# Second feed-forward: its layer norm and the output stores taken into one block

## The chip, the cores and the metric

The kernel runs on one core of one Trainium2 chip. The metric is the device time of one execution in microseconds (us); a time given for a kernel is the median of its runs. A profile shows one execution; its "span" runs from the first to the last instruction.

## The reference, cut to what matters

Two transformer layers on an activation `x` of 4 batches x 512 tokens x 256 channels, all in float32. Only the last line is touched by the change:

```
x = x + L0_attn(layernorm(x), ...)      # gated delta rule, 32 heads
x = x + L0_ffn(layernorm(x), ...)       # 1024 inner channels
x = x + L1_attn(layernorm(x), ...)      # grouped attention
x = x + L1_ffn(layernorm(x), ...)       # 704 inner channels, integer weights

def layernorm(x):  (x - mean) / sqrt(var + 1e-5)      # over the 256 channels
def L1_ffn(x):     silu(x @ Wg.T) * (x @ Wu.T) @ Wd.T   # W = (wq - 128) * scale
```

## The kernel before, in words

`x` lives in SBUF from the first load to the last store, tokens on partitions: 16 tiles of 128 tokens x 256 channels, CH = 4 tiles to a batch (B = 4 batches, T = 512 tokens). `xnT` holds the normalised activation turned round, channels on partitions, in CK = 2 halves of 128 channels. There are 8 PSUM banks of 128 x 512 floats.

A stage of the kernel is a block: each engine has a program of its own, the programs meet by semaphores, and all engines wait for each other at a block's end. `program` (L1971) calls the stages in turn. After the attention come three blocks:

1. **The norm** (`norm_phase`, L1296, with the programs of `layer_norm`, L47). For each batch VectorE (DVE) takes statistics (four BATCH_NORM_STATS2, L65, four aggregates, L69, and the sum with epsilon, L72), GpSimd (POOL) raises that to the power -0.5 (L96), VectorE normalises four tiles (L79), TensorE (PE) turns them with eight 128 x 128 transposes (L106) and ScalarE (ACT) copies the two banks into `xnT` (L115). VectorE takes the statistics of batch b+1 ahead of normalising batch b.
2. **The feed-forward** (`ffn`, L1306). The 704 inner channels are padded to 6 tiles of 128 (`FF2`). For tile i of a batch TensorE computes the gate (4 matmul records of 512 columns, L1329), the up projection (the same, L1335) and then the down projection of tile i-1 (8 records of 256 columns, L1344) into the four banks Y; gate and up have two banks each, used in turn by i % 2. ScalarE applies silu to the gate (L1369), VectorE multiplies by up (L1386) and, after the last tile of a batch, adds the four Y banks to `x` (L1392). Batch 0 is written out, batches 1 to 3 are a hardware loop (`Fori`).
3. **The stores** (L2010 to L2015). SyncE (SP) issues one DMA of 512 KB for each batch and waits for all four.

The order on an engine is the order of its program. Here is the one on TensorE:

```
for i in range(tiles):
    gate_up(blk, i, first)      # waits silu_done, hid_ready of tile i-2
    if i:
        down(blk, i - 1, first) # waits hid_ready of tile i-1
down(blk, tiles - 1, first)
```

Of the kernel before, what the change touches and what calls it, by code (L numbers as in the profile page):

```python
# [12 lines left out]
FP32 = mybir.dt.float32  # L13
BF16 = mybir.dt.bfloat16
INT32 = mybir.dt.int32
ALU = mybir.AluOpType
ACT = mybir.ActivationFunctionType
AX = mybir.AxisListType

P = 128  # L20
B, T, C = 4, 512, 256
TILES = B * T // P
CH = T // P
CK = C // P
# [12 lines left out]
LN_EPS, RMS_EPS, NORM_EPS = 1e-5, 1e-6, 1e-12  # L37
# [1130 lines left out]
FF2 = -(-DIM2 // P)  # L1168
# [124 lines left out]
                store(a)  # L1293


def norm_phase(nc, sem, banks, keep, use):  # L1296
    with ExitStack() as ctx:
        v, g, t, s, _ = layer_norm(nc, ctx, sem, use, keep["x"], keep["xnT"], keep["ident"], banks[0:4])
        block = ctx.enter_context(nc.Block())
        block.vector(lambda dve: v(dve))  # L1300
        block.gpsimd(g)
        block.tensor(t)
        block.scalar(s)


def ffn(nc, sem, banks, keep, name, wg, wu, wd, inner, sg_scale=None, su_scale=None, beside=None):  # L1306

    x, xnT = keep["x"], keep["xnT"]
# [86 lines left out]
                body(blk, False)  # L1395

KVH, GRP, HD = 8, 4, 8  # L1400
# [535 lines left out]
def dequantise(nc, ctx, sem, keep, ins):  # L1936


    def sb(n, shape, dt=FP32):
        return ctx.enter_context(nc.sbuf_tensor("dq_" + n, shape, dt))  # L1940
    qg, qu, qd = sb("qg", [P, CK, FF2 * P], INT32), sb("qu", [P, CK, FF2 * P], INT32), sb("qd", [P, FF2, C], INT32)
    sd = sb("sd", [P, C])
    loaded, step = sem("dq_loaded"), sem("dq_step")

    def sync(sp):
        for dst, src in ((qg[:], ins["q_gate"]), (qu[:], ins["q_up"]), (sd[:], ins["s_down"].partition_broadcast(P)),
                         (qd[:], ins["q_down"]), (keep["s_gate"][:], ins["s_gate"]), (keep["s_up"][:], ins["s_up"])):
            sp.dma_start(dst, src).then_inc(loaded, 16)

    def gpsimd(pool):  # L1950
        pool.wait_ge(loaded, 16 * 6)
        nc.gpsimd.tensor_scalar(keep["wg2"][:], qg[:], -ZERO_POINT, None, ALU.add)
        nc.gpsimd.tensor_scalar(keep["wu2"][:], qu[:], -ZERO_POINT, None, ALU.add)
        nc.gpsimd.tensor_scalar(keep["wd2"][:], qd[:], -ZERO_POINT, None, ALU.add).then_inc(step, 1)
        pool.wait_ge(step, 1)
        nc.gpsimd.tensor_tensor(keep["wd2"][:], keep["wd2"][:], sd[:].unsqueeze(1).broadcast_to((P, FF2, C)), ALU.mult)
    return sync, gpsimd
# [13 lines left out]
def program(nc, ins, out):  # L1971
    with ExitStack() as ctx:
        sem = Semaphores(nc, ctx)
        banks = [ctx.enter_context(nc.psum_tensor(f"bank{i}", [P, 512], FP32)) for i in range(8)]

        def sb(stack, n, shape, dt=FP32):
            return stack.enter_context(nc.sbuf_tensor(n, shape, dt))
        keep = {"x": sb(ctx, "x", [P, TILES * C]), "xnT": sb(ctx, "xnT", [P, CK, B * T]), "ident": sb(ctx, "ident", [P, P]),
                "ones": sb(ctx, "ones", [P, BLK]), "eye_b": sb(ctx, "eye_b", [P, P], BF16), "cmask": sb(ctx, "cmask", [P, P], BF16),
                "cmaskT": sb(ctx, "cmaskT", [P, P], BF16)}  # L1980
        with ExitStack() as first:
            keep["gates"] = sb(first, "gates", [P, ITERS * NG * U])
            keep["convw"] = sb(first, "convw", [P, NK * NCV * TAPS])
            keep["normw"] = sb(first, "normw", [P, 1])
            keep["eye4"] = sb(first, "eye4", [P, BLK // QUARTERS, BLK])
            keep["tri"] = sb(first, "tri", [P, 4, P])
            keep["lowmask"] = sb(first, "lowmask", [P, P])
            keep["rows_written"] = sem("rows_written")
            first_norm_and_gates(nc, sem, banks, keep, ins)
            delta_rule(nc, sem, banks, keep, ins)  # L1990
        with ExitStack() as third:
            for name in ("wg2", "wu2"):
                keep[name] = sb(third, name, [P, CK, FF2 * P])
            keep["wd2"] = sb(third, "wd2", [P, FF2, C])
            keep["s_gate"], keep["s_up"] = sb(third, "s_gate", [P, FF2]), sb(third, "s_up", [P, FF2])
            with ExitStack() as second:
                for name in ("wg1", "wu1"):
                    keep[name] = sb(second, name, [P, CK, SPL_OUT])
                keep["wd1"] = sb(second, "wd1", [P, FF1, C])
                spline_weights(nc, sem, banks, keep, ins)  # L2000
                ffn(nc, sem, banks, keep, "ff1", keep["wg1"], keep["wu1"], keep["wd1"], SPL_OUT,
                    beside=lambda inside: dequantise(nc, inside, sem, keep, ins))
            attention(nc, sem, banks, keep, ins)
            norm_phase(nc, sem, banks, keep, 3)
            ffn(nc, sem, banks, keep, "ff2", keep["wg2"], keep["wu2"], keep["wd2"], FF2 * P, keep["s_gate"], keep["s_up"])
        x = keep["x"]
        written = sem("written")
        block = ctx.enter_context(nc.Block())

        @block.sync  # L2010
        def _(sp):
            for b in range(B):
                sp.dma_start(out[b * T:(b + 1) * T, :].rearrange("(j p) c -> p j c", p=P),
                             x[:, CH * b * C:CH * (b + 1) * C].rearrange("p (j c) -> p j c", c=C)).then_inc(written, 16)
            sp.wait_ge(written, 16 * B)  # L2015


def layouts(d):
# [89 lines left out]
```

## Time and profile before

| | |
|---|---|
| median of 3 runs | 3148.52 us (3140.98 to 3149.99) |
| the profiled execution | 3150.22 us |
| its span | 3148.4 us |
| mean granted TensorE clock, share of 2.4 GHz | 0.962 |
| TensorE busy (matmul) | 2868.4 us, 91% of the span |
| VectorE, ScalarE, GpSimd busy | 2174.7, 1422.1, 1760.0 us |
| norm block, first to last instruction | 2996.8 to 3013.4 us |
| feed-forward block | 3013.7 to 3140.1 us |
| stores | 3140.4 us to the end at 3148.4 |

Times in the trace count from the start of the span. Matmul ends are modelled, so that the start of a row and the start of the next one say more than a row's duration. "PEclk" is the granted clock of TensorE as a share of 2.4 GHz: 0.5 is its lower level, 1.2 GHz.

### The profile page before, as it was taken

The numbers are of one execution on the slowest core, as the hardware profiler recorded it, in microseconds if no ns is written. First come the engines' busy times: TensorE is split into PE (matmuls) and PEld (weight loads), VectorE is DVE, ScalarE is ACT, GpSimd is POOL, SyncE is SP. The second block draws the span as 40 slices with busy tenths as digits, with TensorE's granted clock in tenths as the row PEclk, the third lists the DMA queues.
The fourth block names the chain that finished last, engine by engine and source line by source line (L and its number), as shares of the span: only waits on it lengthen the run. The fifth ranks groups of instructions, "written<-read, shape, count | busy, mean of one in ns | idle before, by whom it ended". The sixth has DMA issues, their size and how long they took to land. (4 is left out here: it accounts for less than half of the span.)

```text
span 3148.4 us, 61848 instructions
## 1 busy us (share of the span) xinstructions
PE 2868.4 (91%) x17860; PEld 1853.8 (59%) x17860; DVE 2174.7 (69%) x5438; ACT 1422.1 (45%) x4087; POOL 1760.0 (56%) x4461
## 2 busy tenths in 40 slices
PE   4489999999999999999999999999979968999988
PEld 3266666666666666666666666666666534444355
DVE  4477888878787888888788788888663147666421
ACT  2244555445454545545445455545442103556611
POOL 1577777777777777777777777777511033330000
PEclk7799999999999999999999999999989978999989
DMA  1122122122212212122122212212021033211000
GB/s 66 29 50 61 45 56 63 42 51 50 59 39 62 55 43 63 45 54 58 49 50 52 59 39 62 55 43 59 16 69 32 0 97 93 82 49 40 2 1 27
DMA packets 265908, 154.81 MB, mean 49 GB/s; under 512 B 219488, under 2 KB 238944, under 8 KB 264672
## 3 DMA queue, kind: packets, MB, share of 16 engines
q1 hardware_dynamic: 264384, 149.60, 18.2%
q8 instruction: 180, 2.95, 0.4%
q14 instruction: 192, 1.57, 0.2%
q10 hardware_dynamic: 1152, 0.69, 0.1%
HBM read 116.52 MB, written 33.29 MB: 48 GB/s over the span
## 5 line engine op out<-in xcount | busy, mean ns | idle before, releaser
L885 POOL TENSOR_TENSOR gd_tmp<-gd_W,gd_dg 128x60 f32<-128x60 f32 (+24 forms) x1984 | 550.8, 278 | 307.5 <-DMA gd_dg<-lt_blocks 155.5
L888 POOL TENSOR_TENSOR gd_W<-gd_W,gd_tmp 128x60 f32<-128x60 f32 (+24 forms) x1984 | 565.6, 285 | 157.6 <-POOL gd_tmp L885 1.5
L481 PE MATMUL bank<-xnT,gd_wvz 128*128 128x512 f32 x1024 | 486.9, 599 | 14.8 <-DMA gd_wvz<-in_w_vz 11.3
L924 DVE SCALAR_TENSOR_TENSOR gd_cvv<-bank,gd_cw,gd_cvv 128x511 f32<-128x511 f32 (+2 forms) x384 | 284.5, 741 | 67.4 <-ACT gd_cvv L730 65.0
L924 DVE SCALAR_TENSOR_TENSOR gd_kq<-bank,gd_cw,gd_kq 128x511 f32<-128x511 f32 (+2 forms) x384 | 287.2, 748 | 41.8 <-ACT gd_kq L725 30.9
L469 PE MATMUL bank<-xnT,gd_wkq 128*128 128x512 f32 x512 | 259.3, 637 | 59.2 <-DVE gd_zs L947 44.6
L481 PEld LDWEIGHTS bank<-xnT,gd_wvz 128*128 128x128 f32 x1024 | 185.7, 192 | 150.3 <-issue 139.3
L1875 DVE TENSOR_REDUCE at_mx<-bank 128x1 f32<-128x512 f32 (+3 forms) x352 | 208.3, 637 | 77.8 <-PE bank L1651 67.6
L518 PE MATMUL bank<-gd_wo,gd_gated 128*128 128x256 f32 x1040 | 260.2, 384 | 1.7 <-DVE x L1010 0.9
L1750 ACT ACTIVATE at_prob<-bank 128x512 f32<-128x512 f32 x320 | 180.0, 596 | 106.8 <-PE bank L1667 56.8
L796 ACT ACTIVATE gd_qss<-bank,gd_gt 128x128 f32<-128x128 f32 x384 | 120.3, 364 | 234.0 <-PE bank L599 234.0
L518 PEld LDWEIGHTS bank<-gd_wo,gd_gated 128*128 128x128 f32 x1040 | 189.8, 193 | 23.7 <-issue 1.6
L469 PEld LDWEIGHTS bank<-xnT,gd_wkq 128*128 128x128 f32 x512 | 94.6, 201 | 180.4 <-issue 121.9
L791 ACT ACTIVATE gd_uh<-bank 128x256 f32<-128x256 f32 x256 | 98.4, 384 | 214.4 <-DVE gd_us L1065 152.5
L734 ACT ACTIVATE gd_zt<-bank 128x512 f32<-128x512 f32 x128 | 76.5, 597 | 252.5 <-PE bank L481 252.5
L868 POOL TENSOR_TENSOR gd_rms<-gd_ms,gd_halves 128x8 f32<-128x8 f32 x65 | 106.4, 1637 | 128.8 <-DVE gd_ms L998 120.0
L618 PEld LDWEIGHTS bank<-gd_uh,gd_attT 128*128 128x128 f32 x1024 | 145.7, 190 | 49.9 <-issue 30.1
L725 ACT ACTIVATE gd_kq<-bank,gd_cw 128x512 f32<-128x512 f32 x128 | 87.9, 688 | 176.8 <-PE bank L469 176.7
L756 ACT ACTIVATE gd_junk<-gd_O 128x128 bf16<-128x128 f32 x520 | 155.3, 305 | 20.5 <-DVE gd_O L1082 20.5
L742 ACT ACTIVATE gd_E<-gd_gm,gd_gt 128x128 f32<-128x128 f32 x512 | 161.7, 390 | 2.5 <-POOL gd_gm L858 2.5
L1065 DVE TENSOR_SCALAR gd_us<-bank,gd_cr 128x128 f32<-128x128 f32 x384 | 116.3, 344 | 62.7 <-PE bank L605 62.4
L858 POOL TENSOR_TENSOR gd_gm<-gd_gm,lowmask 128x1024 f32<-128x1024 f32 x64 | 150.8, 2356 | 11.6 <-DMA gd_gm<-decay_rows 11.6
(215 smaller groups left out, 6189.4 us busy)
## 6 DMA issues: line engine op xcount, KB each, us to landing
gd_gm<-decay_rows SPq DMA_DIRECT2D x64, 512.0 KB, 3.6
gd_dg<-lt_blocks SPq DMA_DIRECT2D x256, 128.0 KB, 2.7
q_parts<-at_parts SPq DMA_DIRECT2D x24, 384.0 KB, 3.6
at_qp<-q_parts SPq DMA_DIRECT2D x8, 1152.0 KB
gd_wvz<-in_w_vz SPq DMA_DIRECT2D x16, 512.0 KB, 4.1
lt_blocks<-gd_Nt SPq DMA_DIRECT2D x256, 32.0 KB, 1.7
xt_blocks<-gd_W SPq DMA_DIRECT2D x256, 32.0 KB, 2.0
gd_XTa<-xt_blocks SPq DMA_DIRECT2D x256, 32.0 KB, 2.0
```

The source lines that it names most:

```text
L469: last = nc.tensor.matmul(PJ[n][:], wkq[:, c, n * D:(n + 1) * D], xnT[:, c, b * T:(b + 1) * T], start=(c == 0), stop=(c == CK - 1))
L481: last = nc.tensor.matmul(PJ[m % 2][:], wvz[:, c, m * D:(m + 1) * D], xnT[:, c, b * T:(b + 1) * T], start=(c == 0), stop=(c == CK - 1))
L518: last = nc.tensor.matmul(YB[:, (n % 2) * C:(n % 2 + 1) * C], gated[:, e, n * P:(n + 1) * P], wo[:, e * C:(e + 1) * C], start=(e == 0), st ...
L618: last = nc.tensor.matmul(QO[:, HH * D + e * D:HH * D + (e + 1) * D], A[:, HH * n + e, :], uh[:, e, :], start=True, stop=True)
L742: last = nc.scalar.activation(E[:, u, 1:], gm[:, u, :], ACT.Exp, bias=gt[b][:, G_LOG, u:u + 1])
L756: last = nc.scalar.activation(junk[:, u, :], O[:, u, :], ACT.Square, accum_out=ssq[:, u:u + 1])
L858: nc.gpsimd.tensor_tensor(gm[:], gm[:], lowmask[:].unsqueeze(1).broadcast_to((P, U, P)), ALU.add).then_inc(gm_ready, 1)
L885: nc.gpsimd.tensor_tensor(part, W[:, 0:rows, s:s + 1].broadcast_to((P, rows, cols)), dg[:, s:s + 1, s + 1:].broadcast_to((P, rows, cols)), ...
L888: last = nc.gpsimd.tensor_tensor(W[:, 0:rows, s + 1:], W[:, 0:rows, s + 1:], part, ALU.add)
L924: return nc.vector.scalar_tensor_tensor(dst[:, s:], bank[:, 0:T - s], cw[b][:, n, k:k + 1], dst[:, s:], ALU.mult, ALU.add)
L1750: nc.scalar.activation(prob[:, n % (2 * TH), :], PT[n % 2][:], ACT.Exp, scale=SCALE).then_inc(p_ready, 1)
L1875: nc.vector.tensor_reduce(mx[:, u % 2, h:h + heads], SC[n % 3][:, 0:heads * keys].rearrange("p (g n) -> p g n", g=heads), AX.X, ALU.max).t ...
```

## The change

`norm_phase` and the block of the stores are removed, and the second feed-forward has a function of its own, `last_ffn`, with one block for norm, feed-forward and stores. No loop remains: all four batches are written out.

- Only batch 0 is normalised ahead of the matmuls, through banks Y[0] and Y[1].
- For batch b+1, VectorE takes the statistics ahead of the product of tile 0 of batch b, and normalises ahead of the product of tile 1. TensorE does the eight transposes (`turn`) after gate and up of tile TURN = 2, ahead of the down projection of tile 1, into the second gate and second up bank. ScalarE copies them (`store`) after the silu of tile 2. TensorE's gate of tile 3 waits for these copies, since it needs the bank.
- SyncE issues a DMA of 256 KB when two of a batch's four tiles have been added, eight DMAs in all.

The diff, cut to its core (what the removed `layer_norm` did in the same words is left out):

```diff
--- before.py
+++ after.py
@@ -1293,16 +1293,6 @@
                 store(a)
-def norm_phase(nc, sem, banks, keep, use):
-    with ExitStack() as ctx:
-        v, g, t, s, _ = layer_norm(nc, ctx, sem, use, keep["x"], keep["xnT"], keep["ident"], banks[0:4])
-        block = ctx.enter_context(nc.Block())
-        block.vector(lambda dve: v(dve))
-        block.gpsimd(g)
-        block.tensor(t)
-        block.scalar(s)
...
+def last_ffn(nc, sem, banks, keep, out):
...
+    tiles, TURN = FF2, 2
+    with ExitStack() as ctx:
...
+        GATE, UP, Y = banks[0:2], banks[2:4], banks[4:8]
...
+        block = ctx.enter_context(nc.Block())
+        def halves(b):
+            return (Y[0], Y[1]) if b == 0 else (GATE[(TURN + 1) % 2], UP[(TURN + 1) % 2])
+        @block.tensor
+        def _(pe):
+            def turn(b):
+                pe.wait_ge(xn_ready, b + 1)
+                if b:
+                    pe.wait_ge(silu_done, (b - 1) * tiles + TURN)
+                    pe.wait_ge(hid_ready, (b - 1) * tiles + TURN)
+                for h in range(CK):
+                    for j in range(CH):
+                        last = nc.tensor.transpose(halves(b)[h][:, j * P:(j + 1) * P], xn[:, b % 2, j, h * P:(h + 1) * P], ident[:])
+                last.then_inc(turned, 1)
+            def gate_up(b, i):
+                n = b * tiles + i
+                if i == 0:
+                    pe.wait_ge(stored, CK * (b + 1))
+                if i == TURN + 1 and b + 1 < B:
+                    pe.wait_ge(stored, CK * (b + 2))
+                if n >= 2:
+                    pe.wait_ge(silu_done, n - 1)
+                for h in range(CK):
+                    last = nc.tensor.matmul(GATE[i % 2][:], wg[:, h, i * P:(i + 1) * P], xnT[:, h, b * T:(b + 1) * T], start=(h == 0), stop=(h == CK - 1))
+                last.then_inc(gate_ready, 1)
+                if n >= 2:
+                    pe.wait_ge(hid_ready, n - 1)
+                for h in range(CK):
+                    last = nc.tensor.matmul(UP[i % 2][:], wu[:, h, i * P:(i + 1) * P], xnT[:, h, b * T:(b + 1) * T], start=(h == 0), stop=(h == CK - 1))
+                last.then_inc(up_ready, 1)
+            def down(b, i):
+                pe.wait_ge(hid_ready, b * tiles + i + 1)
+                if i == 0 and b:
+                    pe.wait_ge(y_added, b * CH)
+                for n in range(CH):
+                    last = nc.tensor.matmul(Y[n][:, 0:C], hid[:, i % 2, n * P:(n + 1) * P], wd[:, i, :], start=(i == 0), stop=(i == tiles - 1))
+                    if i == tiles - 1:
+                        last.then_inc(y_ready, 1)
+                if i < tiles - 1:
+                    last.then_inc(down_done, 1)
+            turn(0)
+            for b in range(B):
+                for i in range(tiles):
+                    gate_up(b, i)
+                    if i == TURN and b + 1 < B:
+                        turn(b + 1)
+                    if i:
+                        down(b, i - 1)
+                down(b, tiles - 1)
+        @block.scalar
+        def _(act):
+            def store(b):
+                act.wait_ge(turned, b + 1)
+                for h in range(CK):
+                    nc.scalar.activation(xnT[:, h, b * T:(b + 1) * T], halves(b)[h][:], ACT.Copy).then_inc(stored, 1)
+            store(0)
+            for b in range(B):
+                for i in range(tiles):
+                    n = b * tiles + i
+                    act.wait_ge(gate_ready, n + 1)
+                    if n >= 2:
+                        act.wait_ge(hid_ready, n - 1)
+                    nc.scalar.activation(sg[:, i % 2, :], GATE[i % 2][:], ACT.Silu, scale=sg_scale[:, i:i + 1]).then_inc(silu_done, 1)
+                    if i == TURN and b + 1 < B:
+                        store(b + 1)
+        @block.gpsimd
+        def _(pool):
+            nc.gpsimd.memset(half[:], -0.5).then_inc(const, 1)
+            pool.wait_ge(const, 1)
+            for b in range(B):
+                pool.wait_ge(var_ready, b + 1)
+                if b >= 2:
+                    pool.wait_ge(xn_ready, b - 1)
+                nc.gpsimd.tensor_tensor(rstd[:, b % 2, :], ve[:, b % 2, :], half[:], ALU.pow).then_inc(rstd_ready, 1)
+        @block.vector
+        def _(dve):
...
+            statistics(0)
+            normalise(0)
+            for b in range(B):
+                for i in range(tiles):
+                    n = b * tiles + i
+                    if b + 1 < B and i == 0:
+                        statistics(b + 1)
+                    if b + 1 < B and i == 1:
+                        normalise(b + 1)
+                    dve.wait_ge(silu_done, n + 1)
+                    dve.wait_ge(up_ready, n + 1)
+                    if i >= 2:
+                        dve.wait_ge(down_done, b * (tiles - 1) + i - 1)
+                    nc.vector.scalar_tensor_tensor(hid[:, i % 2, :], UP[i % 2][:], su_scale[:, i:i + 1], sg[:, i % 2, :], ALU.mult, ALU.mult).then_inc(hid_ready, 1)
+                for n in range(CH):
+                    dve.wait_ge(y_ready, b * CH + n + 1)
+                    part = x[:, (b * CH + n) * C:(b * CH + n + 1) * C]
+                    nc.vector.tensor_tensor(part, part, Y[n][:, 0:C], ALU.add).then_inc(y_added, 1)
+        @block.sync
+        def _(sp):
+            for b in range(B):
+                for half_ in range(2):
+                    n = b * CH + 2 * half_
+                    sp.wait_ge(y_added, n + 2)
+                    sp.dma_start(out[n * P:(n + 2) * P, :].rearrange("(j p) c -> p j c", p=P),
+                                 x[:, n * C:(n + 2) * C].rearrange("p (j c) -> p j c", c=C)).then_inc(written, 16)
+            sp.wait_ge(written, 16 * 2 * B)
 KVH, GRP, HD = 8, 4, 8
@@ -2001,18 +2145,7 @@
                 ffn(nc, sem, banks, keep, "ff1", keep["wg1"], keep["wu1"], keep["wd1"], SPL_OUT,
                     beside=lambda inside: dequantise(nc, inside, sem, keep, ins))
             attention(nc, sem, banks, keep, ins)
-            norm_phase(nc, sem, banks, keep, 3)
-            ffn(nc, sem, banks, keep, "ff2", keep["wg2"], keep["wu2"], keep["wd2"], FF2 * P, keep["s_gate"], keep["s_up"])
-        x = keep["x"]
-        written = sem("written")
-        block = ctx.enter_context(nc.Block())
-        @block.sync
-        def _(sp):
-            for b in range(B):
-                sp.dma_start(out[b * T:(b + 1) * T, :].rearrange("(j p) c -> p j c", p=P),
-                             x[:, CH * b * C:CH * (b + 1) * C].rearrange("p (j c) -> p j c", c=C)).then_inc(written, 16)
-            sp.wait_ge(written, 16 * B)
+            last_ffn(nc, sem, banks, keep, out)
 def layouts(d):
```

## Rows read from the trace of the kernel before

**Rows 1.** The page: busy time, share of the span and instructions of each engine.

```profile
PE 2868.4 (91%) x17860; PEld 1853.8 (59%) x17860; DVE 2174.7 (69%) x5438; ACT 1422.1 (45%) x4087; POOL 1760.0 (56%) x4461
```

**Rows 2.** The chain that ended last, from 2996 us: start us, us, what.

```profile
3013.71 3.72 PE bank L1329 x4
3017.43 1.72 PE bank L1335 x4
...
3136.10 3.47 PE bank L1344 x16
```

**Rows 3.** Timeline of the norm: start us, us, engine, line, operation, count, idle before.

```profile
2996.86 1.41 DVE L65 BATCH_NORM_STATS2 ln_stats<-x 128x6 f32<-128x256 f32 x4 [0.32 <-PEq L1498]
2999.04 1.04 POOL L96 TENSOR_TENSOR ln_rstd<-ln_ve,ln_neghalf 128x4 f32<-128x4 f32 x1 [2.10 <-DVE ln_ve L72]
...
3000.72 1.38 DVE L79 TENSOR_SCALAR ln_xn<-x,ln_mv,ln_rstd 128x256 f32<-128x256 f32 x4
...
3002.15 1.97 PE L106 MATMUL bank<-ident,ln_xn 128*128 128x128 f32 x8 [6.07 <-DVE ln_xn L79]
...
3004.16 1.08 ACT L115 ACTIVATE xnT<-bank 128x512 f32<-128x512 f32 x2 [9.36 <-PE bank L106]
...
3008.60 3.68 PE L106 MATMUL bank<-ident,ln_xn 128*128 128x128 f32 x16 [1.26 <-DVE ln_xn L79]
```

**Rows 4.** Timeline of the last stores.

```profile
3138.41 1.71 DVE L1392 TENSOR_TENSOR x<-x,bank 128x256 f32 x4 [1.36 <-PE bank L1344]
...
3140.41 3.41 SPq L2013 DMA_DIRECT2D out_y<-x  x4
```

**Rows 5.** Timeline of TensorE in the attention's norm: batch 0, then its projections.

```profile
2550.48 1.97 PE L106 MATMUL bank<-ident,ln_xn 128*128 128x128 f32 x8 [6.19 <-DVE ln_xn L79]
2553.71 6.74 PE L1627 MATMUL bank<-xnT,at_wq 128*128 128x512 f32 x8 [1.26 <-ACT xnT L115]
2560.29 3.60 PE L1627 MATMUL bank<-xnT,at_wk 128*128 128x512 f32 x8
```

**Rows 6.** The spline stage: timeline of TensorE, transposes between matmuls.

```profile
2345.83 1.04 PE L106 MATMUL bank<-ident,ln_xn 128*128 128x128 f32 x8
2346.70 2.32 PE L1261 MATMUL bank<-spl_diag,spl_basis 128*128 128x256 f32 x10
```

**Rows 7.** DVE, last add of batch 0 and first products of batch 1.

```profile
3045.42 1.72 DVE L1392 TENSOR_TENSOR x<-x,bank 128x256 f32<-128x256 f32 x4 [1.35 <-PE bank L1344]
3050.22 0.75 DVE L1386 SCALAR_TENSOR_TENSOR ff_hid<-bank,s_up,ff_sg 128x512 f32<-128x512 f32 x1 [3.08 <-PE bank L1335]
3053.65 0.75 DVE L1386 SCALAR_TENSOR_TENSOR ff_hid<-bank,s_up,ff_sg 128x512 f32<-128x512 f32 x1 [2.68 <-PE bank L1335]
```

**Rows 8.** A piece of the chain in batch 1: down of tile 1.

```profile
3058.70 1.73 PE bank L1344 x8
```

**Rows 9.** Busy time by stretch: PE, PEld, DVE, ACT, POOL, PEclk, DMA share, GB/s.

```profile
2652.00:2996.00 344.00, 333.47 (x2096) 147.72 (x2094) 206.78 (x390) 202.09 (x375) 65.55 (x86) 1.00 0.16 44
...
3008.60:3012.30 3.70, 3.68 (x16) 3.28 (x16) 1.38 (x4) 1.09 (x2) 0.00 (x0) 0.50 0.01 2
...
2631.00:2642.00 11.00, 10.85 (x41) 3.64 (x42) 10.18 (x18) 2.06 (x3) 7.60 (x9) 0.53 0.62 215
...
3142.00:3143.00 1.00, 0.00 (x0) 0.00 (x0) 0.00 (x0) 0.00 (x0) 0.00 (x0) 1.00 1.02 335
```

**Rows 10.** ScalarE's table loads of line 1369 (ns; first and last start, us).

```profile
L1369 ACT ACT_TABLE_LOAD  x2: 1283/1283/1283, 2378.9 to 3013.7; - x2
```

**Rows 11.** Timeline of ScalarE between two table loads.

```profile
2552.48 1.08 ACT L115 ACTIVATE xnT<-bank 128x512 f32<-128x512 f32 x2 [12.73 <-PE bank L106]
...
2640.20 1.28 ACT L1750 ACT_TABLE_LOAD   x1
```

**Rows 12.** DMA landings: a middle-sized transfer of the page, and the stores.

```profile
q_parts<-at_parts SPq DMA_DIRECT2D x24, 384.0 KB, 3.6
...
DMA to landing us min/median/max: 3.0/4.6/5.5
```

More of the change, by code:

```diff
@@ L1395, in _, with sb, statistics, normalise @@
                 body(blk, False)
+def last_ffn(nc, sem, banks, keep, out):
+    x, xnT, ident = keep["x"], keep["xnT"], keep["ident"]
+    wg, wu, wd, sg_scale, su_scale = keep["wg2"], keep["wu2"], keep["wd2"], keep["s_gate"], keep["s_up"]
+    tiles, TURN = FF2, 2
+    with ExitStack() as ctx:
+        def sb(n, shape):
+            return ctx.enter_context(nc.sbuf_tensor("lf_" + n, shape, FP32))
+        sg, hid = sb("sg", [P, 2, T]), sb("hid", [P, 2, T])
+        stats, mv = sb("stats", [P, 2, CH, 6]), sb("mv", [P, 2, CH, 2])
+        ve, rstd, half = sb("ve", [P, 2, CH]), sb("rstd", [P, 2, CH]), sb("half", [P, CH])
+        xn = sb("xn", [P, 2, CH, C])
+        GATE, UP, Y = banks[0:2], banks[2:4], banks[4:8]
+        gate_ready, up_ready, silu_done, hid_ready = (sem(f"ff2_{n}") for n in ("gate", "up", "silu", "hid"))
+        down_done, y_ready, y_added, written = sem("ff2_down"), sem("ff2_y"), sem("ff2_y_added"), sem("written")
+        stats_done, var_ready, rstd_ready, xn_ready = sem("lf_stats"), sem("lf_var"), sem("lf_rstd"), sem("lf_xn")
+        turned, stored, const = sem("lf_turned"), sem("lf_stored"), sem("lf_const")
+        block = ctx.enter_context(nc.Block())
[74 more added lines that the diff above has]
+        def _(dve):
+            def statistics(b):
+                for j in range(CH):
+                    last = nc.vector.bn_stats(stats[:, b % 2, j, :], x[:, (CH * b + j) * C:(CH * b + j + 1) * C])
+                last.then_inc(stats_done, 1)
+                dve.wait_ge(stats_done, 2 * b + 1)
+                for j in range(CH):
+                    last = nc.vector.bn_aggr(mv[:, b % 2, j, :], stats[:, b % 2, j, :])
+                last.then_inc(stats_done, 1)
+                dve.wait_ge(stats_done, 2 * b + 2)
+                nc.vector.tensor_scalar(ve[:, b % 2, :], mv[:, b % 2, :, 1], LN_EPS, None, ALU.add).then_inc(var_ready, 1)
+            def normalise(b):
+                dve.wait_ge(rstd_ready, b + 1)
+                if b >= 2:
+                    dve.wait_ge(turned, b - 1)
+                for j in range(CH):
+                    last = nc.vector.tensor_scalar(xn[:, b % 2, j, :], x[:, (CH * b + j) * C:(CH * b + j + 1) * C], mv[:, b % 2, j, 0:1],
+                                                   rstd[:, b % 2, j:j + 1], ALU.subtract, ALU.mult)
+                last.then_inc(xn_ready, 1)
+            statistics(0)
[25 more added lines that the diff above has]
+            sp.wait_ge(written, 16 * 2 * B)
```

## The prediction

> **What bounds the kernel now.** I read the page first: TensorE's matmuls are busy for 91% of the span [rows 1]. The change touches only the last 152 us, so the rest of the reading is there. The chain that ended last shows that from 3013.71 us TensorE alone sets the time: gate, up and down follow each other without a gap, to 3136.10 + 3.47 = 3139.57 [rows 2]. All other engines wait for it there. Two stretches of this end part are not TensorE's. The first is the norm, from 2996.86 to 3013.71, 16.9 us: VectorE, GpSimd, TensorE and ScalarE hand four batches along, and TensorE sits idle before each turn [rows 3]. The feed-forward of batch 0 needs only batch 0, whose copies are over at 3004.16 + 1.08 = 3005.24. The second is the stores: the last add ends at 3138.41 + 1.71 = 3140.12, the first store is issued at 3140.41 [rows 4], and the span ends at 3148.4. So 8.3 us pass in which only DMA engines work.
>
> **1. The norm ahead of the feed-forward: -8.9 us.** For batch 0 the statistics are the same work; GpSimd's power ends at 2999.04 + 1.04 = 3000.08 [rows 3]. Before, VectorE normalised at 3000.72, behind the statistics of batch 1. Now it goes on at once, which I put at 3000.18 (0.1 us for the handover: from TensorE, whose transposes end at 3002.15 + 1.97 = 3004.12, to ScalarE at 3004.16 it is 0.04 us [rows 3]; I allow somewhat more for GpSimd). So TensorE turns at 3002.15 - 0.54 = 3001.6. From the first transpose to the first matmul that needs the copies, the attention's norm takes 2553.71 - 2550.48 = 3.23 us, at the same low clock and with the same wait for the same two copies [rows 5]. So the first gate starts at 3004.84 in place of 3013.71: -8.87. If VectorE got nothing from the order, it would be 3002.15 + 3.23 = 3005.38, -8.3. These are the ends. The border between norm and feed-forward lies inside this stretch and goes with it.
>
> **2. Three turns inside the matmul stream: +2.7 us.** Twenty-four transposes of batches 1 to 3 now stand on the path. At the low clock sixteen take 3.68 us, 0.23 each [rows 3]. At the high clock, between matmuls, eight take 2346.70 - 2345.83 = 0.87 us from start to start [rows 6]. The stream runs at the high clock, so I take 0.9 for a turn, 2.7 in all, with 2.6 and 5.5 (all at the low clock) as ends.
>
> **3. What waits could come with them: nothing.** Each has a cover; I name its size.
> - VectorE's statistics of the next batch, 2999.04 - 2996.86, say 2.0 us with the wait for the aggregates [rows 3], stand ahead of the product of tile 0, where VectorE idles 3.08 us [rows 7]. Its four normalising instructions, 1.38 us, stand ahead of the product of tile 1, where it idles 2.68. Margins 1.1 and 1.3 us. GpSimd's power, 1.04 us, falls between: adds end at 3047.14, statistics at about 3049.1, power at about 3050.4, and normalising begins behind the product at 3050.97 [rows 7]. If this cover were gone, the product would be late, and behind it down of that tile.
> - The turn needs tile 1's banks. Its product ends at 3053.65 + 0.75 = 3054.40 [rows 7], and the turn's place in the program is at 3058.70, where down of tile 1 begins now [rows 8].
> - Gate of tile 3 waits for the copies. They end 3005.24 - 3004.12 = 1.12 us after the transposes [rows 3], and down of tile 1, 1.73 us [rows 8], lies between. Margin about 0.5 us; without it at most 1.1 us a batch. On ScalarE the copies stand ahead of the silu of tile 3, which needs its gate 1.7 us later, so nothing queued behind them is late.
> - No table load comes with the copies. ScalarE loaded silu's table at 2378.9 [rows 10] and the next table at 2640.20; the same copies ran at 2552.48 between the two, with no load [rows 11]. The one load that stays, 1.28 us, lies beside the first gate.
> - SyncE's waits are for stores only, and nobody waits for SyncE before the end. Three quarters of the 2 MB now go out while TensorE works, which reads and writes nothing in HBM in this block.
> - The hardware loop is gone and the program of three batches longer. The attention is written out too, with 2096 matmul records in 344 us, twice the rate of the feed-forward, and TensorE is busy 333.47 us of them [rows 9]. I cost it at nothing.
>
> **4. The clock at the start: +0.8 us.** TensorE is at its lower level, 1.2 GHz, at the end of the norm (granted 0.50 [rows 9]), because it idled before. Of the feed-forward's first matmuls four take 3.72 us and the next four 1.72 [rows 2], so the low clock cost 2.0 us. In the attention's case, which is built as the new start will be (eight transposes, 1.26 us idle, then matmuls), eight matmuls took 6.74 us before the next eight took 3.60 [rows 5]: 3.1 us lost. The excess of the second over the first is 1.1 us by these sums and 1.7 if four further matmuls lose 0.43 each; that is one end, none is the other. The two rows are the same event with different luck, so I stand halfway, at 0.8.
>
> **5. The stores: -5.3 us.** The last store is now 256 KB and is issued when the last add is done. From the rows: a 512 KB store on an empty queue lands 3.0 us after its issue [rows 12]; the DMA engines move 335 GB/s when full [rows 9], so 1.56 us of that is data and 1.44 is not. Then 256 KB take 0.78 + 1.44 = 2.2 us. The store of the half ahead of it is issued 0.86 us sooner (two adds of 0.43 [rows 4]) and needs 0.78, so its data is just out of the way. SyncE issues four DMAs in 3.41 us [rows 4], 0.85 each, which just fits too; I add 0.2 for either. With 0.2 from the add to the issue and 0.4 from the last landing to the end of the span, the stretch is 3.0 us in place of 8.3. Ends: 2.6 us if all goes well; and 4.8, if the landing is the 3.6 us of a 384 KB transfer [rows 12] and issue and handover are as slow as they were. So -5.3, between -5.7 and -3.5. The Trainium skill (DMA: Bandwidth & Descriptors) gives a DMA a fixed cost of about 2.0 us, mostly its completion; by that the last landing would take 2.8 us and this term would be an estimate of -4.9. The trace, with 1.44, says less.
>
> **The sum:** -8.9 + 2.7 + 0.8 - 5.3 = **-10.7 us**. With the likely ends (term 2 without its low clock) from -8.3 + 2.8 + 1.7 - 3.5 = -7.3 to -8.9 + 2.6 + 0 - 5.7 = -12.0. The profiled execution took 3150.22 us, with 1.8 around its span; it becomes 3139.5. It stood 1.7 us above the median of the runs, so against the median 3148.52 I forecast **3137.8 us**. What a measurement of this kernel can tell from no change is about 0.3%, 9.4 us: the forecast is just over it.
>
> **Rivals.**
> - *A turn brings the clock down.* For it: sixteen transposes back to back left the granted clock at 0.50 [rows 9]. Against it: after eight transposes amid matmuls ten further matmuls took 2.32 us, 0.23 each, which is high-clock speed [rows 6]. Price: a low stretch like the one at the start, 3.72 us, of which half is lost, 1.9 a turn, 5.7 in all; gain 5.0, 3143.5 us. Chance 0.08. The Trainium skill (TensorE: Matmul & The Clock Gate, Part 4: PE-mode transpose) says that transposes don't count as busy for the clock; by that rule this case would come about.
> - *It stays down, and the kernel is slower.* Place: the stream behind each turn. From 2631 to 2642 TensorE was busy 10.85 of 11 us and yet its granted clock was 0.53 [rows 9], so being busy alone doesn't hold it up. That is 10.3 us at the low level; three such stretches cost 15.5, half their length. The sum is +4.8, 3153.3 us. It decides from 7.1 us of low clock behind each turn; slower by over 0.3% takes 13.4. Against it: there the matmuls were short ones of 72 rows between VectorE's reductions, here they are the full ones that hold 1.00. Chance 0.04.
> - *The copies come too late for gate of tile 3.* For it: the smallest margin of all, 0.5 us. Price: up to 1.1 us and a handover, 1.3 a batch, 3.9 in all; gain 6.8, 3141.7. Chance 0.08.
> - *The stores don't do what the change says*: the last landing is as slow as the median one of before, 4.6 us [rows 12], because its cost isn't in the bytes. Then the stretch is 5.4 us, the gain 8.3, 3140.2. Chance 0.1.
> - The forecast itself: 0.7.
>
> **Range and chances.** The forecast's own mechanism spans 3136.5 to 3141.2. The runs of one kernel here lie between 3140.98 and 3149.99, 7.5 below and 1.5 above their median, for reasons outside this part, and a median of few runs moves with them. With the first and third rival inside, the range is 3130 to 3146. Faster by over 0.3% means under 3139.1: about three quarters of the forecast's 0.7 and a few hundredths from the runs' spread in the rivals, 0.56. Slower 0.03, the rest, 0.41, within.
>
> **What would show each step in the profile after.** The first gate matmul about 3004.8 - 2996.9 = 8 us behind the first statistics (16.9 before); eight transposes in about 0.9 us in three places, with the matmuls around them at 0.43 us a record; no idle time of TensorE ahead of gate of tile 3; a granted clock of 1.00 through the stream; some 3 us from the last add to the end. A wait ahead of the fourth gate, a second low stretch, or a last landing over 3.5 us would each make the prediction wrong at that step, and a stream that doesn't take 125.9 + 2.7 us would at the whole.

## The result, and the profile after

The changed kernel runs in 3130.07 us (median of 9 runs, 3128.73 to 3138.24), the kernel before in 3140.98 (median of 9 runs, 3136.31 to 3149.99). The ratio is 0.9965, with a 95% interval of 0.9951 to 0.9979: 10.9 us by the medians, 0.35%. A run that lies over 1.5% above the fastest of its kernel is left out of every median below (187.90 and 188.15 us, one each of two short kernels). The change by the medians is close to the forecast of 10.7 us, but its interval reaches from 6.6 to 15.4 us and the stretch that was changed lost 12.0, so the nearness of 10.9 to 10.7 is luck. The level is off. The forecast of 3137.8 us was counted from the median of the first three runs of before, 3148.52, and nine runs put that median at 3140.98. The profiled execution after took 3135.55 us, with a span of 3133.7.

The timeline of the changed kernel answers to [rows 2, 3]: the first statistics on VectorE, then TensorE. L1426 are the transposes, L1438, L1443 and L1451 gate, up and down:

```profile
2994.16 1.41 DVE L1497 BATCH_NORM_STATS2 lf_stats<-x 128x6 f32<-128x256 f32 x4 [0.32 <-PEq L1642]
...
2998.84 1.97 PE L1426 MATMUL bank<-ident,lf_xn 128*128 128x128 f32 x8 [5.46 <-DVE lf_xn L1511]
3001.98 3.78 PE L1438 MATMUL bank<-xnT,wg 128*128 128x512 f32 x4 [1.18 <-ACT xnT L1471]
3005.56 2.09 PE L1443 MATMUL bank<-xnT,wu 128*128 128x512 f32 x4
3007.48 1.88 PE L1438 MATMUL bank<-xnT,wg 128*128 128x512 f32 x4
...
3046.20 1.88 PE L1443 MATMUL bank<-xnT,wu 128*128 128x512 f32 x4
3047.91 1.04 PE L1426 MATMUL bank<-ident,lf_xn 128*128 128x128 f32 x8
3048.78 1.89 PE L1451 MATMUL bank<-wd,lf_hid 128*128 128x256 f32 x8
3050.51 1.88 PE L1438 MATMUL bank<-xnT,wg 128*128 128x512 f32 x4
...
3127.06 3.62 PE L1451 MATMUL bank<-wd,lf_hid 128*128 128x256 f32 x16
```

The first gate starts 7.82 us behind the first statistics (2994.16), where it was 16.85. A turn takes 3048.78 - 3047.91 = 0.87 us, and gate of tile 3, at 3050.51, follows down of tile 1 with no gap. The granted clock (the figure behind those of the five engines) is 0.50 at the first gate and 1.00 through the stream with its three turns:

```profile
3002.00:3006.00 4.00, 4.00 (x5) 1.83 (x6) 0.00 (x0) 1.43 (x2) 0.00 (x0) 0.50 0.00 0
3006.00:3131.00 125.00, 124.68 (x404) 74.31 (x402) 32.21 (x70) 19.55 (x30) 2.01 (x2) 1.00 0.04 13
```

VectorE and ScalarE in batch 1 (answering to [rows 7]); L1497, L1504 and L1511 are statistics and normalising, L1527 the product, L1471 the copies:

```profile
3034.79 1.72 DVE L1531 TENSOR_TENSOR x<-x,bank 128x256 f32<-128x256 f32 x4 [1.35 <-PE bank L1451]
3036.42 1.40 DVE L1497 BATCH_NORM_STATS2 lf_stats<-x 128x6 f32<-128x256 f32 x4
...
3038.27 0.17 DVE L1504 TENSOR_SCALAR lf_ve<-lf_mv 128x4 f32<-128x4 f32 x1
3039.59 0.75 DVE L1527 SCALAR_TENSOR_TENSOR lf_hid<-bank,s_up,lf_sg 128x512 f32<-128x512 f32 x1 [1.15 <-PE bank L1443]
3040.26 1.37 DVE L1511 TENSOR_SCALAR lf_xn<-x,lf_mv,lf_rstd 128x256 f32<-128x256 f32 x4
3043.02 0.75 DVE L1527 SCALAR_TENSOR_TENSOR lf_hid<-bank,s_up,lf_sg 128x512 f32<-128x512 f32 x1 [1.39 <-PE bank L1443]
```

```profile
3048.99 1.08 ACT L1471 ACTIVATE xnT<-bank 128x512 f32<-128x512 f32 x2 [1.90 <-PE bank L1426]
3052.43 0.69 ACT L1479 ACTIVATE lf_sg<-bank,s_gate 128x512 f32<-128x512 f32 x1 [2.36 <-PE bank L1438]
```

VectorE still waits for TensorE ahead of both products, 1.15 and 1.39 us: the margins named in the prediction, 1.1 and 1.3. The copies end at 3050.07, 0.44 us ahead of the gate that needs them. The list of waits of TensorE for the whole end part has two entries (us in total, times, longest), both of them ahead of the stream:

```profile
PE bank L1426 <- DVE lf_xn L1511: 5.5, 1, 5.5
...
PE bank L1438 <- ACT xnT L1471: 1.2, 1, 1.2
```

The end, answering to [rows 4, 12], from the timeline and from the view of the output tensor:

```profile
3129.42 1.72 DVE L1531 TENSOR_TENSOR x<-x,bank 128x256 f32<-128x256 f32 x4 [1.35 <-PE bank L1451]
3130.30 1.24 SPq L1539 DMA_DIRECT2D out_y<-x  x2
...
DMA to landing us min/median/max: 2.1/2.2/2.7
```

The last add ends at 3131.14, the second of the last two stores is issued then, and the span ends at 3133.7: 2.6 us in place of 8.3.

Where the whole time went is best seen by stages. "After, again" and the last three rows are runs of the section on the experiments. I took from six profiles of whole kernels the first matmul of the delta rule, of the spline stage and of the attention, the first statistics of the last norm, and the end of the span (us):

| profile | delta rule | spline and first feed-forward | attention | last norm to end | span |
|---|---|---|---|---|---|
| before | 2268.1 | 222.4 | 443.2 | 151.5 | 3148.4 |
| after | 2258.8 | 222.4 | 447.2 | 139.5 | 3133.7 |
| after, again | 2269.3 | 222.3 | 445.3 | 139.1 | 3142.7 |
| stores late | 2271.5 | 222.4 | 445.2 | 144.4 | 3146.7 |
| norms first | 2268.6 | 222.5 | 445.2 | 145.8 | 3147.4 |
| warm | 2264.5 | 222.4 | 445.0 | 136.6 | 3132.0 |

The end part lost 12.0 us. The two profiled executions differ by 14.7, and the rest, 2.7, is in stages whose code is the same in both: 9.3 less in the delta rule, 4.0 more in the attention and 2.6 more ahead of the first matmul, which comes at 63.2 and 65.8 us and stands in no column. The delta rule spans 12.7 us over the six, the attention 4.0.

### The profile page after: what moved, and what is told of

It reads as the page before. It is cut to its first block and busy times, and to the rows that moved or that the text cites. A ratio compares the mean times of both kernels' runs of the same rounds, so it can differ in the third digit from the quotient of the medians.

```text
span 3133.7 us, 61717 instructions
## 1 busy us (share of the span) xinstructions
PE 2865.1 (91%) x17860; PEld 1853.7 (59%) x17860; DVE 2174.0 (69%) x5438; ACT 1421.0 (45%) x4087; POOL 1752.6 (56%) x4461
## 5 line engine op out<-in xcount | busy, mean ns | idle before, releaser
L469 PE MATMUL bank<-xnT,gd_wkq 128*128 128x512 f32 x512 | 255.9, 630 | 57.3 <-DVE gd_zs L947 30.5
L618 PE MATMUL bank<-gd_uh,gd_attT 128*128 128x128 f32 x1024 | 156.4, 275 | 0.5 <-ACT gd_uh L791 0.5
```

The source lines that it names most:

```text
L469: last = nc.tensor.matmul(PJ[n][:], wkq[:, c, n * D:(n + 1) * D], xnT[:, c, b * T:(b + 1) * T], start=(c == 0), stop=(c == CK - 1))
L618: last = nc.tensor.matmul(QO[:, HH * D + e * D:HH * D + (e + 1) * D], A[:, HH * n + e, :], uh[:, e, :], start=True, stop=True)
```

## The experiments

Since the end part is what the change touches, and the stages ahead move by as much as the change is worth, I tried most edits in short kernels that keep only the end part. They leave out both attention layers and the first feed-forward: `x`, the identity and the integer weights are loaded, and the last layer norm and feed-forward run on them. The short kernels of 1, of 2 to 5 and of 6 and 7 ran on three different chips, so beside the medians I compare their profiles, whose rows agree from chip to chip: in the four that share the new start the first gate comes 7.82 to 7.83 us behind the first statistics.

**1. The short kernel, old and new.** The edit, in `program`, shortened:

```diff
-            first_norm_and_gates(...); delta_rule(...); spline_weights(...); ffn(... "ff1" ...); attention(...)
+            only_load(nc, sem, keep, ins)      # x, ident, and dequantise
```

> This kernel leaves out both attention layers and the first feed-forward: x, the identity and the integer weights are loaded, then the old norm block, feed-forward block and store block run as in the kernel before. It is the base of the short kernels. Theory (the change's gain lies wholly in these three blocks, and the spread of the kernel's runs comes from the stages left out): its norm-to-end stretch is 151.6 us as in the kernel before, within 1 us, and its runs agree within 2 us. Rival (the end part itself is what varies): its runs lie 5 to 10 us apart.

> The same short kernel with the changed last block. Theory: 11 to 12.5 us below the short kernel with the old blocks (norm -8.9 or -9.0, turns +2.6, clock at the start 0 to +1.7, stores -5.3 to -5.7), with a spread of no more than 2 us. Rival (part of the measured gain came from the stages ahead, which happened to run faster): the gain here is well below 10.

Measured: 184.70 us (184.44 to 186.07, 4 runs) and 174.77 us (174.13 to 175.18, 4 runs), 9.9 less. From the first statistics to the end of the span it is 184.3 - 32.82 = 151.5 and 173.3 - 32.97 = 140.3, 11.1 less. So the gain is there without any of the stages ahead. By the profiles it is what I had expected, by the medians 1 us less; the profiled run of the old one, 186.07, was the slowest of its four. The terms named in the expectation add up to 9.9 to 12.1, and not to its 11 to 12.5. The timelines show the term that differs from the whole kernel (old, then new):

```profile
32.82 1.41 DVE L65 BATCH_NORM_STATS2 ln_stats<-x 128x6 f32<-128x256 f32 x4 [32.82 <-PEq L1974]
...
49.66 3.69 PE L1329 MATMUL bank<-xnT,wg 128*128 128x512 f32 x4 [1.43 <-PEq L1297]
53.19 1.88 PE L1335 MATMUL bank<-xnT,wu 128*128 128x512 f32 x4
54.91 1.88 PE L1329 MATMUL bank<-xnT,wg 128*128 128x512 f32 x4
```

```profile
32.97 1.40 DVE L1497 BATCH_NORM_STATS2 lf_stats<-x 128x6 f32<-128x256 f32 x4 [32.97 <-PEq L2118]
...
40.79 3.78 PE L1438 MATMUL bank<-xnT,wg 128*128 128x512 f32 x4 [1.18 <-ACT xnT L1471]
44.37 2.89 PE L1443 MATMUL bank<-xnT,wu 128*128 128x512 f32 x4
47.10 1.88 PE L1438 MATMUL bank<-xnT,wg 128*128 128x512 f32 x4
```

Gate and up of the first tile took 5.25 us in the old, 6.31 in the new: there up, too, ran in part at half the speed. That is the term for the clock, +1.1 here, where the pair of whole kernels has 5.50 - 5.28 = +0.2. The runs of the short kernels lie 1.6 and 1.1 us apart (3.5 for the old one with its run of 187.90, which is over the 2 us expected), those of the kernel before on the same chip (3143.52 to 3160.92, 18 runs) 17.4.

**2. The stores alone put back**, whole and short.

```diff
-                for half_ in range(2):
-                    sp.wait_ge(y_added, n + 2)
+            sp.wait_ge(y_added, TILES)
+            ...                               # four DMAs of 512 KB
```

> The changed kernel, whole, with only the stores put back: SyncE waits for the last add of all and then issues four DMAs of 512 KB. Theory: from the last add to the end of the span 8.2 us again in place of 2.6, so 5.7 us above the changed kernel in the profile's last stretch, and a median near 3136. Rival (the end is bound by a fixed cost of the last landing): at most 3.4 us above, SyncE's issue time alone.

> The short kernel with the new block (it leaves out both attentions and the first feed-forward), and only the stores put back to four of 512 KB behind the last add. Theory: 5.3 to 5.7 us above the short kernel with the new block (174.8 us). Rival (whole kernel's run with this edit showed only 4.9 us more in the last stretch, so a part of the early stores' gain is given back elsewhere): 4.9 or less.

Measured: the whole kernel 3152.72 us (3145.32 to 3160.39, 10 runs), ratio to before 0.9995 (0.9981 to 1.0009); the short one 180.01 us (178.96 to 180.13, 4 runs), 5.2 over the short new one, between the 5.3 of the theory and the 4.9 of the rival. The expected median near 3136 was wrong, since this chip runs the kernel before at 3155.27; the profile of the whole kernel answers the question:

```profile
3136.95 1.72 DVE L1531 TENSOR_TENSOR x<-x,bank 128x256 f32<-128x256 f32 x4 [1.35 <-PE bank L1451]
3138.69 3.41 SPq L1537 DMA_DIRECT2D out_y<-x  x4
```

From the last add, at 3138.67, to the end at 3146.7 it is 8.0 us, where the changed kernel has 2.6: 5.5 us. The stretch from the norm on is only 4.9 longer than in the profile after because its first gate and up took 4.93 us in place of 5.50. In the short pair it is 8.0 against 2.5, 5.5 us too, with a first gate and up of 6.09 in place of 6.31. That is more than the 3.4 us that a fixed cost of the last landing would have left, and nothing of the early stores' gain is given back in the stream. The edit puts back both the time and the size of the stores; which of the two is worth how much was not tried. By the medians this whole kernel is only 2.6 us under the one before (interval from 2.8 more to 6.0 less), though its last stretch is 7.1 shorter than in the profile before. Its attention stage is 2.0 longer there; the medians don't say which stage took the difference.

**3. The norms alone put first**, whole and short: all four turns ahead of the first gate, through the Y banks in pairs.

```diff
-            turn(0)
+            for b in range(B): turn(b)
...
-                    if i == TURN and b + 1 < B: turn(b + 1)
```

> The changed kernel, whole, with all four norms ahead of the first gate again, still in one block and with the early stores. Theory: the first gate starts 16.8 us behind the first statistics in place of 7.8, the stream is 2.6 us shorter without its three turns, sum +6.4 us, a median near 3136.5. Rival (the turns in the stream also disturb the clock or the banks): the stream gets shorter by more than 3.5 us, and the sum is under +5.5.

> The short kernel with the new block, and only the four norms put ahead of the first gate again. Theory: 6.3 us above the short kernel with the new block (9.0 of start less 2.6 of three turns), less up to 1 us if the low clock at the start was longer in that one. Rival (the low clock eats more of the early start than I allowed): under 5.

Measured: the whole kernel 3148.42 us (3143.05 to 3153.33, 9 runs), ratio to before 0.9976 (0.9963 to 0.9989). The expected median near 3136.5 was wrong like the one above, as it was counted from the level of the first measurement. The last stretch is 145.8 us, 6.3 over that of after; the short one 179.81 us (178.99 to 180.87, 4 runs), 5.0 over the short new one, or 179.1 - 33.07 = 146.0 against 140.3, 5.7, by the profiles. The stretch of the whole kernel is as the theory has it. The short pair is 1.3 under it by the medians, at the edge of the rival's "under 5", and within it by the profiles. The short kernel's timeline:

```profile
33.07 1.41 DVE L1492 BATCH_NORM_STATS2 lf_stats<-x 128x6 f32<-128x256 f32 x4 [33.07 <-PEq L2112]
...
49.65 3.78 PE L1435 MATMUL bank<-xnT,wg 128*128 128x512 f32 x4 [1.18 <-ACT xnT L1467]
...
55.48 1.88 PE L1435 MATMUL bank<-xnT,wg 128*128 128x512 f32 x4
```

The first gate comes at 16.58 in place of 7.82 us, 8.8 later; gate and up of the first tile take 5.83 us in place of 6.31, and the three turns are gone from the stream: 8.8 - 0.5 - 2.6 = 5.7.

**4. The turn behind down of tile 1** (short), to take away what covers the copies.

```diff
-                    if i == TURN and b + 1 < B:
-                        turn(b + 1)
                     if i:
                         down(b, i - 1)
+                    if i == TURN and b + 1 < B:
+                        turn(b + 1)
```

> The short kernel with the new block, where only the order on TensorE is changed: the turn comes behind the down projection of tile 1, directly ahead of gate of tile 3, so nothing lies between the transposes and the gate that waits for their copies. Theory (down of tile 1 is what hides the copies): TensorE waits 1.1 to 1.3 us ahead of gate of tile 3 in three batches, 3.4 to 3.9 us in all. Rival (the queue hides them some other way): under 1 us in all. Third possibility: the waits bring the clock down, and it is over 6.

Measured: 179.01 us (178.56 to 179.56, 4 runs), 4.2 over the short new one. The timeline of batch 0 and the list of waits:

```profile
57.41 1.04 PE L1426 MATMUL bank<-ident,lf_xn 128*128 128x128 f32 x8
59.62 1.98 PE L1438 MATMUL bank<-xnT,wg 128*128 128x512 f32 x4 [1.18 <-ACT xnT L1471]
61.44 1.88 PE L1443 MATMUL bank<-xnT,wu 128*128 128x512 f32 x4
```

```profile
PE bank L1438 <- ACT xnT L1471: 4.7, 4, 1.2
```

One of the four waits is the one at the start; the other three are new. From turn to gate it is 2.21 us in place of 0.87 for the turn alone, 1.3 more, and the gate after the wait takes 0.1 longer: 1.4 a batch, 4.3 in all, somewhat over the 3.9 that I had set as the upper end, which counted the waits alone. Down of tile 1 is the cover. A wait of 1.2 us did not bring the clock down: up, behind it, takes the 1.88 us of the stream.

**5. Each turn in the stream four times over** (short).

```diff
-                for h in range(CK):
+                for h in list(range(CK)) * (4 if b else 1):
```

> The short kernel with the new block, with the transposes of each of the three turns in the stream done four times over, 32 in place of 8, nothing else changed. Theory (a transpose at the high clock costs 0.109 us and leaves the clock alone): 3 x 24 x 0.109 = 7.8 us more, granted clock 1.00 through the stream. Rival (transposes do not hold the clock, 3.5 us of them bring it down): a granted clock of 0.5 in or behind each turn, and 10 us more or over.

Measured: 182.58 us (182.34 to 182.79, 4 runs), 7.8 over the short new one, as the theory says to the tenth. From the timeline, and the busy time of 41 to 44.4 and of 48 to 175 us (PE, PEld, DVE, ACT, POOL, PEclk, DMA share, GB/s):

```profile
55.52 3.66 PE L1426 MATMUL bank<-ident,lf_xn 128*128 128x128 f32 x32
59.01 1.89 PE L1451 MATMUL bank<-wd,lf_hid 128*128 128x256 f32 x8
60.74 1.88 PE L1438 MATMUL bank<-xnT,wg 128*128 128x512 f32 x4
```

```profile
41.00:44.40 3.40, 3.40 (x4) 1.44 (x5) 0.00 (x0) 1.18 (x1) 0.00 (x0) 1.00 0.00 0
48.00:175.00 127.00, 127.00 (x457) 78.74 (x456) 29.52 (x65) 19.06 (x29) 2.01 (x2) 1.00 0.04 13
```

Thirty-two transposes in a row, 3.49 us, left the granted clock at 1.00. The figure needs a second look in the short kernels: the first line says 1.00 as well, over the first gate, whose four records took 3.58 us in place of 1.72. What settles it is the durations, 0.109 us a transpose (0.23 at the low clock) and (60.74 - 59.01) / 8 = 0.22 us a record of the down projection behind them.

**6. The hardware loop written out**, in the old blocks (short).

```diff
-            with pe.Fori(1, NB) as blk:
+            for blk in range(1, NB):
                 body(blk, False)
```

> The short kernel with the old blocks (it leaves out both attentions and the first feed-forward), where only batches 1 to 3 of the second feed-forward are written out in place of the hardware loop. Theory (the loop cost nothing and the longer program costs nothing): within 0.5 us of the short kernel with the old blocks, 184.8 us. Rival (fetching a longer program stalls an engine): over 1 us more. Third (the loop's end cost something that the change took away): over 1 us less.

Measured: 185.24 us (184.35 to 186.33, 3 runs) against 184.70. The medians differ by the half us that I had set, inside spreads of 1.6 to 2.0, so by them it is not settled. The profiles settle it: from the first gate (49.93 and 49.66) to the end of the last add (176.31 and 176.05) it is 126.4 us in both. The loop cost nothing.

**7. TensorE kept busy ahead of the first gate**, and the last two tiles stored one by one, short and whole.

```diff
+            for _ in range(5):
+                nc.tensor.matmul(Y[2][:, 0:256], wg[:, 0, 0:P], wg[:, 0, 0:256], start=True, stop=True)
             turn(0)
+            ...                               # one more of these
```

> The short kernel with the new block and two additions. TensorE does five matmuls of 256 columns on weights, into a bank whose contents are overwritten later, while it would wait for batch 0's norm, and one more behind the first turn; and the last two of a batch's tiles at the very end are stored one by one, 128 KB each. Theory (the first gates and ups run at the low clock only because TensorE was idle before): the first eight records of gate and up take 3.5 us in place of 6.3, so 2.9 us less, perhaps 1 us more of it from the first turn, and 0.4 us less at the end; a median of 171.5 or under. Rival (the filling matmuls delay the first turn, or the clock rises no sooner): within 1 us of 174.8.

> The changed kernel, whole, with the same two additions. Theory: the stretch from the first statistics of the last norm to the end of the span is 136 to 137.5 us in place of 139.5; against the changed kernel on the same chip 2 to 3.5 us less, which the spread of the stages ahead can hide in the medians. Rival: the stretch stays at 139 or over.

Measured: the short kernel 171.94 us (171.10 to 172.11, 5 runs), 2.8 under the short new one and a little over the 171.5 expected; by the profiles, from the first statistics on, it is 136.6 against 140.3, 3.7 less. Its timeline from the first filling matmul:

```profile
32.72 4.46 PE L1457 MATMUL bank<-wg 128*128 128x256 f32 x10 [32.72 <-PEq L2123]
37.40 1.09 PE L1426 MATMUL bank<-ident,lf_xn 128*128 128x128 f32 x8 [0.23 <-DVE lf_xn L1515]
38.33 0.60 PE L1460 MATMUL bank<-wg 128*128 128x256 f32 x2
39.67 1.98 PE L1438 MATMUL bank<-xnT,wg 128*128 128x512 f32 x4 [0.74 <-ACT xnT L1475]
41.49 1.88 PE L1443 MATMUL bank<-xnT,wu 128*128 128x512 f32 x4
43.21 1.88 PE L1438 MATMUL bank<-xnT,wg 128*128 128x512 f32 x4
```

The turn takes about half its time, the gate starts 6.95 us behind the first statistics (32.72), 0.9 sooner, and gate and up of the first tile take 3.54 us. So the low clock there came from the idle time ahead, and it can be had back. The two last tiles stored one by one gave 0.1 us (2.4 from the last add to the end, for 2.5), where I had expected 0.4. In the whole kernel the same matmuls keep the clock up over 2.29 us of idle time ahead of the turn, and gate and up of the first tile take 3005.91 - 3002.37 = 3.54 us:

```profile
3000.10 1.09 PE L1426 MATMUL bank<-ident,lf_xn 128*128 128x128 f32 x8 [2.29 <-DVE lf_xn L1515]
...
3002.37 1.98 PE L1438 MATMUL bank<-xnT,wg 128*128 128x512 f32 x4 [0.74 <-ACT xnT L1475]
...
3005.91 1.88 PE L1438 MATMUL bank<-xnT,wg 128*128 128x512 f32 x4
```

Its last stretch is 136.6 us, 2.5 to 2.9 under that of the changed kernel, but the medians don't show it: 3140.23 us (3133.84 to 3144.43, 6 runs), ratio to before 0.9960 (0.9947 to 0.9974), and the changed kernel beside it has 0.9959.

**8. The changed kernel once more**, on another chip.

> The changed kernel, unaltered, beside the kernel before on one more chip, for its level. Theory (the end part is the whole of the change and the spread comes from the delta rule and the attention, which the change leaves alone): last stretch 139 to 141 us, spline stage and first feed-forward 222.4 us, while the delta rule takes anything from 2258 to 2272; a ratio to the kernel before of 0.9955 to 0.9975 whatever the level. Rival (the change reaches into the stages ahead): a ratio outside that, or a delta rule always shorter than that of the kernel before on the same chip.

Measured: 3139.39 us (3132.41 to 3148.08, 7 runs), the kernel before 3151.80 (3147.57 to 3160.69, 12 runs), ratio 0.9959 (0.9943 to 0.9974): 12.4 us, within the interval of the first measurement. Its delta rule took 2269.3 us, more than the 2268.1 of before in the first profile, so a shorter delta rule does not come with the change. For the attention this is open: it took 443.2 us in the one profile of the kernel before and 445.0 to 447.2 in all five with the new block, and one profile does not say whether the change costs it 2 us.

## Why the prediction was right, and where it was wrong

| term | forecast | profiles of before and after |
|---|---|---|
| first gate behind first statistics | -8.9 | 16.85 to 7.82: -9.0 |
| three turns in the stream | +2.7 | 3 x 0.87: +2.6 |
| clock at the start | +0.8 | rest of the stream: +0.1 |
| last add to end | -5.3 | 8.28 to 2.56: -5.7 |
| sum | -10.7 | -12.0 |

The sizes come from one profile of each kernel; against "after, again" the sum is -12.4. The rest of the stream is what is left from the first gate to the end of the last add: 3140.12 - 3013.71 = 126.41 us before, 3131.14 - 3001.98 = 129.16 after, less the 2.6 of the turns.

**The step that failed is the last one of the sum**: "It stood 1.7 us above the median of the runs, so against the median 3148.52 I forecast 3137.8 us." It takes the median of three runs as the kernel's level. Nine runs have it at 3140.98, and the forecast level missed by 7.7 us, over two thirds of the change itself; read against 3140.98, 3137.8 promises 3.2 us, under a third of what came. The spread of three runs, 9 us, was on the page and was put into the range, not into the level; the measured 3130.07 is at the range's very edge, 3130. The stage table shows where such a difference can sit: delta rule and attention, up to 12.7 and 4.0 us between profiles. What in the delta rule varies was not tried. Its wait of TensorE for the projected z (L947), 44.6 us in the profile before and 30.5 in the one after, goes along with it in these two but not over all, so that is argued, not shown.

Inside the sum the term with the largest miss is the clock's, +0.8 for +0.1; that of the stores is 0.4 too small. The measured -12.0 is the end of the range from -7.3 to -12.0 that the prediction gave its mechanism. Two of its sums don't come out of its own terms, and nothing hangs on either: the -7.3 uses +2.8 for the turns, for which it has no row (with 2.7 it is -7.4), and the term of the stores with a landing of 2.8 us would be -4.7 and not -4.9.

**1. The norm ahead: right.** Norms first gives back 6.3 us of the last stretch in the whole kernel, for 6.4 forecast by terms 1 and 2 with the measured sizes.

**2. The turns: right**, 0.87 us each, and 0.109 for a transpose by the fourfold turns.

**3. The covers: right, with their sizes.** VectorE's margins were 1.15 and 1.39 us for 1.1 and 1.3, the copies' 0.44 for about 0.5. Taking down of tile 1 away cost 1.4 us a batch, for the 1.3 of the rival. No table load came: the one load in the block is that of silu. The loop cost nothing: 126.4 us from the first gate to the last add with it and without it.

**4. The clock: right in kind, too high by 0.7 in the measured pair.** Gate and up of the first tile, 3.44 us at 2.4 GHz, took 5.28 before and, with the early start, 5.50, 4.98 and 4.93 in three whole kernels, where TensorE had idled 5.5 us ahead of the turn, and 6.31, 6.09, 6.50 and 6.00 in four short ones, where it had done nothing before it for over 37 us. So two things are in these figures: within each group, where the program is the same up to there, chance; between the groups, something of the start that no run takes apart. Against before that is -0.4 to +1.2, so the ends of 0 and +1.7 were too high by about half a microsecond. The attention's 3.1 us loss, the upper row, was matched only by the 6.50.

**5. The stores: right, 0.4 too small.** The last landing is 2.2 us as worked out. SyncE issues a 256 KB store in 0.4 us, where I had 0.85 from the 512 KB ones, so the 0.2 us added for it were not needed, and the add hands over to the store in under 0.1. The Trainium skill (DMA: Bandwidth & Descriptors, Anatomy of one DMA — SWDGE (gpsimd) path) fits its fixed cost of about 2.0 us to DMAs that GpSimd issues; with it and 0.78 us of data the landing is an estimate of 2.8. These are SyncE's, and the trace has 2.1 to 2.2 for six of the eight; the two of the first batch took 2.5 and 2.7.

**The rivals.** That a turn brings the clock down, and that it stays down, are both refuted: the granted clock was 1.00 from 3006 to 3131 us of the changed kernel, with all three turns inside, and the fourfold turns, 3.49 us each, did not slow the matmuls behind them. The Trainium skill (TensorE: Matmul & The Clock Gate, Part 4: PE-mode transpose) says that transposes don't count as busy in the way that matmuls do. This kernel does not show it for a clock that is already up: 32 transposes ran at 0.109 us each and the matmuls behind them at full speed. A longer row than 3.49 us was not tried, and whether transposes alone would raise the clock, the sixteen in [rows 3], at 0.50 throughout, leave open. The late copies did not come, with 0.44 us to spare. The stores did what the change says: 2.2 us for the last landing, and not 4.6.

## What to carry to other kernels

When one stage needs only a part of what the stage ahead delivers, cost the move by three numbers: when its first input is ready, what the moved work costs on the engine that now sets the time, and the idle time of every other engine at the place where it goes in. Here the margins read from the idle times held to 0.1 us, and stores split and issued early were worth nearly as much as the norm, 5.7 of the 12.0 us. Before naming a level, look at how far the shown runs lie apart: a change of 0.3% can be forecast to a microsecond as a difference and still be off by most of its own size as a time.

## What the runs showed of the hardware

The same program, with the same code ahead of the change, had medians of 3140.98, 3155.27, 3153.08 and 3151.80 us in four measurements on the chips it was given, and the delta rule, the same code, took from 2258.8 to 2271.5 us in the six profiles of whole kernels, while the spline stage and first feed-forward took 222.3 to 222.5 in all. A start of TensorE from idle cost gate and up of the first tile 1.5 to 3.1 us beyond the 3.44 at 2.4 GHz: 4.93 to 5.50 us in three whole kernels and 6.00 to 6.50 in four short ones, each group with the same program up to there. It cost 0.1 us where five filling matmuls stood ahead, in the short kernel and in the whole one. Transposes of 128 x 128 in float32 took 0.109 us each at the high clock, 32 in a row, and 0.23 at the low one. Of eight stores of 256 KB, issued by SyncE in pairs, six landed in 2.1 to 2.2 us and the two of the first batch in 2.5 and 2.7; the fastest of four of 512 KB, issued back to back, landed in 3.0 to 3.3.
